# Banded attention: the far keys' exponentials zeroed by GpSimd's select in place of TensorE's mask products

**Profiler page.** The page is one execution under the profiler, slowest core; times in us unless marked ns, Lnnn a source line. Parts: engine busy times, 40 slices in busy tenths (PEclk is TensorE's granted clock), DMA queues, the critical chain, the costliest instruction groups (busy, mean ns, idle before and its releaser), DMA issues. The chain is left out here.

```text
span 2161.9 us, 43072 instructions
## 1 busy us (share of the span) xinstructions
PE 1869.8 (86%) x12279; PEld 1032.0 (48%) x12280; DVE 1322.5 (61%) x3145; ACT 1130.7 (52%) x2578; POOL 557.3 (26%) x545
## 2 busy tenths in 40 slices
PE   3896599999999999999779769999788629998885
PEld 3795123333233233332369655555567515665674
DVE  7455688888788788886355574443331338884411
ACT  2344137777677677777634523333335525666354
POOL 2563000000000000000056425667237420000375
PEclk6898579999899999999979889999899868999998
DMA  4673200000000000000047400000325321110145
GB/s 89 201 226 113 81 12 12 12 16 20 13 13 12 13 13 13 12 12 1 20 155 227 133 1 1 1 1 1 80 68 156 100 87 52 58 47 21 57 149 139
DMA packets 107475, 131.85 MB, mean 61 GB/s; under 512 B 26251, under 2 KB 65803, under 8 KB 107275
## 3 DMA queue, kind: packets, MB, share of 16 engines
q1 hardware_dynamic: 95179, 107.88, 16.3%
q0 software_dynamic: 9984, 20.47, 3.4%
q10 hardware_dynamic: 2112, 1.05, 0.2%
HBM read 107.09 MB, written 21.76 MB: 60 GB/s over the span
## 5 line engine op out<-in xcount | busy, mean ns | idle before, releaser
L1345 DVE TENSOR_REDUCE full_part_max<-ps 128x1 f32<-128x512 f32 x1024 | 635.6, 683 | 105.1 <-PE ps L1234 103.9
L1324 ACT ACTIVATE full_p<-ps 128x512 f32<-128x512 f32 x1024 | 539.0, 602 | 272.2 <-PE ps L1244 269.5
L1234 PE MATMUL ps<-full_ks,full_qs 72*128 72x512 bf16 x1024 | 405.2, 403 | 26.7 <-DMA full_ks<-ones_bf 26.7
L1244 PE MATMUL ps<-full_qs,full_ks 75*128 75x512 bf16 x1024 | 387.1, 388 | 9.2 <-issue 4.8
L1257 PE MATMUL ps<-full_p,full_vh 128*32 128x512 f32 x2048 | 277.6, 614 | 0.8 <-ACT full_p L1324 0.7
L1244 PEld LDWEIGHTS ps<-full_qs,full_ks 75*128 75x128 bf16 x1024 | 98.3, 99 | 316.6 <-ACT full_p L1324 235.0
L1234 PEld LDWEIGHTS ps<-full_ks,full_qs 72*128 72x128 bf16 x1024 | 101.5, 99 | 189.9 <-DVE full_part_max L1345 92.1
L1205 POOL COPY full_vh<-xn 128x128 f32 (+1 forms) x16 | 4.6, 292 | 682.5 <-PE ps L1257 682.4
L1324 ACT ACTIVATE window_p<-ps 128x384 f32<-128x384 f32 (+1 forms) x256 | 113.2, 482 | 91.7 <-PE ps L1225 89.8
L1742 POOL TENSOR_TENSOR wide_total<-wide_total,wide_p 128x512 f32<-128x512 f32 x112 | 143.1, 1277 | 69.5 <-ACT wide_p L1843 59.6
L1843 ACT ACTIVATE wide_p<-ps 128x512 f32<-128x512 f32 x128 | 76.5, 599 | 156.3 <-PE ps L1765 153.4
(11 more groups left out here) (520 smaller groups left out, 3053.1 us busy)
## 6 DMA issues: line engine op xcount, KB each, us to landing
moe0a_experts_w<-in_L_ffn_W SPq DMA_DIRECT2D x78, 256.0 KB
moe0b_experts_w<-in_L_ffn_W SPq DMA_DIRECT2D x78, 256.0 KB
moe1a_experts_w<-in_L_ffn_WuT SPq DMA_DIRECT2D x39, 256.0 KB
moe1b_experts_w<-in_L_ffn_WuT SPq DMA_DIRECT2D x39, 256.0 KB
full_qs<-parts_scratch SPq DMA_DIRECT2D x48, 96.0 KB
full_ks<-parts_scratch SPq DMA_DIRECT2D x16, 288.0 KB
window_qs<-parts_scratch SPq DMA_DIRECT2D x48, 96.0 KB
window_ks<-parts_scratch SPq DMA_DIRECT2D x16, 288.0 KB
```

The source lines that it names most:

```text
L1234: nc.tensor.matmul(bank, qs[t.s][0:ROWS, qt * P:(qt + 1) * P], ks[t.s][0:ROWS, keys], start=True, stop=True).then_inc(max_ready, 1)
L1244: last = nc.tensor.matmul(bank, ks[t.s][:, kt * P:(kt + 1) * P], qs[t.s][:, queries], start=True, stop=not head.MASKED)
L1324: nc.scalar.activation(p[:, ring, p_cols], exp_bank(t, v)[:, 0:queries.stop - queries.start], ACT.Exp, scale=w.scale).then_inc(exp_ready, 1)
L1345: nc.vector.tensor_reduce(part_max[:, u:u + 1], bank, AX.X, ALU.max).then_inc(max_taken, 1)
```

**Timings so far.**

| what | value |
|---|---|
| median of three runs | 2159.36 us (2155.57 to 2175.7) |
| the profiled execution's own time | 2163.67 us |
| its span | 2161.9 us |
| PE busy in the span | 1869.8 us (86%) |
| DVE busy | 1322.5 us (61%) |
| ACT busy | 1130.7 us (52%) |
| POOL busy | 557.3 us (26%) |
| first maxima products of the banded heads | at 1780.6 us |
| last weighting product of the banded heads | at 1970.7 us |
| granted TensorE clock, 1800 to 1960 us | 1.00 |

**Computes.**

```python
def _window_attention(x, w_in, b_in, w_out, b_out):
    ...
    scores = jnp.einsum('btd,ed->bte', x, w_in) + b_in   # split into q, k, v of 16 heads
    ...
    scores = jnp.einsum('bhqd,bhkd->bhqk', q, k) * scale
    diff = idx[:, None] - idx[None, :]
    allowed = jnp.abs(diff) <= WINDOW          # WINDOW = 128
    scores = jnp.where(allowed[None, None, :, :], scores, NEG)
    attn = jax.nn.softmax(scores, axis=-1)
    ctx = jnp.einsum('bhqk,bhkd->bhqd', attn, v)
    ...
    return x + out
```

**Patch.** GpSimd's `affine_select` writes zero over the exponentials outside the band, on the left and right 128 columns of each tile (30 selects a head), and `weigh` waits for GpSimd's semaphore. The mask product is gone. The ring of exponentials has sixteen tiles in place of eight; the late group, the copy and the transpose of the output, and each group of the weighting, come one unit later. VectorE's mask for the maxima stays.

```diff
--- before.py
+++ after.py
@@ -1033,9 +1033,9 @@
     MAX_UNITS = NT
     EXP_UNITS = NT
     PV_GROUPS = NT // 4
-    P_RING, P_COLS, RING = 8, 3 * P, 6
+    P_RING, P_COLS, RING = NT, 3 * P, 6
     MASKED = True
-    LATE_AT, COPY_AT, TURN_AT, NEG_AT = 1, 2, 5, 11
+    LATE_AT, COPY_AT, TURN_AT, NEG_AT = 2, 3, 6, 11
     EARLY, MAX_OVER = 6, 10
 
     @staticmethod
@@ -1050,11 +1050,11 @@
     @staticmethod
     def exp_unit(v):
         tokens, mask = WindowHead.near(v)
-        return v, tokens, mask, mask, v % 8
+        return v, tokens, mask, mask, v
 
     @staticmethod
     def groups_after(v):
-        return max((v - 2) // 4, 0)
+        return max((v - 3) // 4, 0)
 
     @staticmethod
     def exps_before(g):
@@ -1062,7 +1062,7 @@
 
     @staticmethod
     def groups_before(v):
-        return (v - 7) // 4 + 1 if v >= 7 else min((v + 9) // 4, NT // 4 - 1) + 1 - NT // 4
+        return min((v + 1) // 4, NT // 4 - 1) + 1 - NT // 4
 
     @staticmethod
     def group(g):
@@ -1073,7 +1073,7 @@
                 j = i + near
                 if 0 <= j < NT:
                     last = 1 if i + 1 < NT else -1
-                    out.append((q, slice(g * P, (g + 1) * P), j, j % 8, slice((1 - near) * P, (2 - near) * P),
+                    out.append((q, slice(g * P, (g + 1) * P), j, j, slice((1 - near) * P, (2 - near) * P),
                                 near == 0, near == last))
         return out
 
@@ -1105,6 +1105,7 @@
     neg_rows = m.sem(f"{name}_neg_rows")
     scores_ready = m.sem(f"{name}_scores_ready")
     exp_ready = m.sem(f"{name}_exp_ready")
+    cut = m.sem(f"{name}_exp_cut")
     pv_done = m.sem(f"{name}_pv_done")
     out_copied = m.sem(f"{name}_out_copied")
     turned_out = m.sem(f"{name}_turned_out")
@@ -1204,26 +1205,30 @@
                     pool.wait_ge(pv_done, (t.j - (RING - 1)) * G)
                 nc.gpsimd.tensor_copy(vh[:, t.s, :, 0:HD], m.v[:, :, bass.ds(t.j * HD, HD)]).then_inc(v_ready, 1)
 
+            def cut_far(t, v):
+                _, _, _, cols, ring = head.exp_unit(v)
+                pool.wait_ge(exp_ready, t.j * V + (v + 1))
+                if cols.start == 0:
+                    left = p[:, ring, 0:P]
+                    last = nc.gpsimd.affine_select(out=left, in_=left, compare_op=ALU.is_ge, fill=0.0,
+                                                   base=0, pattern=[[1, P]], channel_multiplier=-1)
+                if cols.stop == 3 * P:
+                    right = p[:, ring, 2 * P:]
+                    last = nc.gpsimd.affine_select(out=right, in_=right, compare_op=ALU.is_ge, fill=0.0,
+                                                   base=0, pattern=[[-1, P]], channel_multiplier=1)
+                last.then_inc(cut, 1)
+
             def step(t):
                 if not t.is_at(LAST):
                     copy_v(t.shifted(1))
+                for v in range(V if head.MASKED else 0):
+                    cut_far(t, v)
 
             copy_v(Step(0, 0, RING))
             steps(pool, step)
 
         @block.tensor
         def _(pe):
-            def mask_sides(bank, mask):
-
-                if mask.stop - mask.start == 3 * P:
-                    sides = bank.rearrange("p (i t) -> p i t", t=P)[:, 0:3:2, :]
-                    far = m.far[:].rearrange("p (i t) -> p i t", t=P)[:, 0:3:2, :]
-                elif mask.start == 0:
-                    sides, far = bank[:, 0:P], m.far[:, 0:P]
-                else:
-                    sides, far = bank[:, P:2 * P], m.far[:, 2 * P:]
-                return nc.tensor.matmul(sides, m.ident_bf[:], far, start=False, stop=True)
-
             def take_max(t, u):
                 qt, keys, _ = head.max_unit(u)
                 bank = max_bank(t, u)[:, 0:keys.stop - keys.start]
@@ -1235,24 +1240,21 @@
                                  start=True, stop=True).then_inc(max_ready, 1)
 
             def scores(t, v):
-                kt, queries, mask, _, _ = head.exp_unit(v)
+                kt, queries, _, _, _ = head.exp_unit(v)
                 bank = exp_bank(t, v)[:, 0:queries.stop - queries.start]
                 if v == 0:
                     pe.wait_ge(neg_rows, (t.j + 1) * 16)
                 if not (t.is_at(0) and v < BANKS):
                     pe.wait_ge(exp_ready, t.j * V + (v + 1 - BANKS))
-                last = nc.tensor.matmul(bank, ks[t.s][:, kt * P:(kt + 1) * P], qs[t.s][:, queries],
-                                        start=True, stop=not head.MASKED)
-                if head.MASKED:
-                    last = mask_sides(bank, mask)
-                last.then_inc(scores_ready, 1)
+                nc.tensor.matmul(bank, ks[t.s][:, kt * P:(kt + 1) * P], qs[t.s][:, queries],
+                                 start=True, stop=True).then_inc(scores_ready, 1)
 
             def weigh(t, g):
                 if g == 0:
                     pe.wait_ge(v_ready, t.j + 1)
                     if not t.is_at(0):
                         pe.wait_ge(out_copied, t.j)
-                pe.wait_ge(exp_ready, t.j * V + head.exps_before(g))
+                pe.wait_ge(cut if head.MASKED else exp_ready, t.j * V + head.exps_before(g))
                 for q, cols, kt, ring, p_cols, start, stop in head.group(g):
                     last = nc.tensor.matmul(m.ps[q * VC:(q + 1) * VC, OUT_BANK, cols], vh[:, t.s, kt, :],
                                             p[:, ring, p_cols], start=start, stop=stop)
```

**Predicted.** The prediction took TensorE to bound the banded heads, with VectorE next; allowing for GpSimd's waits, 10.0 us a head. 15 heads x 1.07 = 16 us less, the rest unchanged, gave 2144 us, range 2130 to 2172 us.

**Outcome.** New time over old: 1.0372, so slower.

| | kernel before | changed kernel |
|---|---|---|
| median | 2157.47 us (4 runs) | 2242.78 us (2237.06 to 2247.51, 4 runs) |
| ratio | | 1.0372, 95% interval 1.0342 to 1.0402 |
| span of the profiled execution | 2161.9 us | 2235.3 us |
| mean granted clock over the span | 0.921 | 0.885 |
| start of the first maxima product to start of the last weighting product, banded heads | 1780.6 to 1971.3, 190.7 us | 1770.9 to 2045.8, 274.9 us |

The change made the kernel slower by 3.7%. Nearly all of it lies in the banded heads: 274.9 - 190.7 = 84.2 us, against 85.3 us between the medians.

The account below looks back on a forecast made before the run.

Parts of the forecast that it names:

- TensorE bounds the heads before: Banded heads of the kernel before: TensorE busy 19.95 of 20 us at the full granted clock, VectorE 16.3, ScalarE 13.2.
- The products' removal frees 1.8 us a head: TensorE's queue in banded heads: 16 mask products fewer, 0.11 us each, so 1.8 us a head less, to about 9.3 us.
- 1.07 us is gained since VectorE limits next: Banded heads: VectorE's 9.7 us becomes the next limit; with GpSimd's waits 10.0 us a head, from about 11.07 us.
- VectorE's waiting, put at 0.7 us a head: VectorE in banded heads: waits of four-step negation, transpose and copy, estimated 0.7 us on top of 9.0 us busy.
- The selects run beside the rest, 0.29 us each: GpSimd in banded heads: 30 back-to-back selects, 8.7 us, with the copy 9.0 us a head, beside the other engines' work.
- "The rest of the kernel is unchanged": Everything outside the 15 heads' saving and the last head's drain: no change in time expected.
- room for the selects: Ring of sixteen in banded heads: gives the selects room, a group being issued three units after its last exponential.
- The clock was taken as a constant, 1.00: TensorE in banded heads: priced from a stretch at the full granted clock, with no term for a clock change.
- The way to a slower time that was named, selects 0.44 us apart: GpSimd in banded heads: 13.2 us a head, kernel about 2192 us; slower by over 1% was given 0.12.

**Why the prediction was wrong.**

The main cause of the 85 us is the granted clock of TensorE. In the changed kernel it was at half for most of the banded heads, and a head took 16.93 us on average in place of 11.11: 14 x 5.82 = 81.5 us. It fell all ten times after TensorE, at the full clock, had stood 1.36 us for VectorE's negated maxima. That wait has two main sources, both in the diff: each weighting group was put one unit later, so that one group, 0.86 us of work, came behind the transpose of the maxima instead of ahead of it, and the mask products were gone, so that TensorE came to it earlier still. The selects lengthen it a little: without them it is 1.17 us.

The four corners, all without selects, show that it takes both. With products and old schedule, the kernel before, 2158.52 us and no stand; products alone taken away, 2161.39 us and a stand of 0.33 us; schedule alone made later (with the larger ring), 2172.6 us and 0.88 us (the kernel before took 2161.87 us beside it); both, 2231.65 us and 1.17 us. And the wait is the link: eight idle products put into it, with nothing of the change undone, gave 2159.67 us at a clock of 1.00; the one group issued ahead of the transpose again, with the ring, the selects and the rest of the schedule as changed, gave 2163.72 us. Neither the products' absence nor this order is safe: with the products alone taken away three of ten executions were 27 to 67 us above the median, and with the group issued ahead again three of ten took 2239.78 to 2251.33 us, all six at a lower granted clock over the span than the rest.

The wait alone is not the whole cause. In the changed kernel with the mask products put back TensorE stood 1.06 us in each steady head and 1.17 us ahead of the last transpose, and the clock stayed at 1.00 (2175.1 us). With mask products and selects both out it fell after each of eleven stands of 1.17 or 1.18 us. So the missing products count twice: they lengthen the wait, and a wait as long as one that did no harm beside them was followed by the half clock without them.

Point by point:

- TensorE bounds the heads before: right, 19.95 of 20 us busy at the full clock.
- The products' removal frees 1.8 us a head, of which 1.07 us is gained since VectorE limits next: with the products alone taken away a head took 10.45 to 10.60 us in place of 11.10 at the full clock, so 0.5 to 0.65 us. Right in kind, and nearly twice too large. The mis-sized term is VectorE's waiting, put at 0.7 us a head: there VectorE was busy 17.1 of 20 us, so 9.0 us of a head as predicted, and idle for 1.5 us, 0.4 us of it for the transpose and most of the rest for scores that TensorE hadn't made. And this gain did not reach the median (2161.39 us).
- The selects run beside the rest, 0.29 us each: right, and better than said. They started 0.24 to 0.25 us apart. Their cost is small: with mask products and later schedule both in place, selects in or out is 12.14 against 11.96 us a head; without the products it is 2242.78 against 2231.65 us of the kernel.
- "The rest of the kernel is unchanged", and with it the schedule within the head: this step failed. The diff moves three constants and the groups by one unit, and the prediction read them as room for the selects. It never asked what stands between the moved group and the transpose that did not move. The later schedule alone costs 0.86 us a head and 10.7 us of the kernel (2172.6 against 2161.87 us).
- The clock was taken as a constant, 1.00. This is the larger failure: a stretch at full clock was priced with fewer products in it, and no term asked whether the clock would stay. It cost 5.8 us a head. The way to a slower time that was named, selects 0.44 us apart, didn't happen; the slowdown came another way.

The Trainium skill, "TensorE: Matmul & The Clock Gate", "HAM oscillation — how this bites in real kernels", tells of a matmul kernel whose array waits for a DMA in every tile and falls back to the slow clock each time, and names as the cure a loop order that keeps the array busy. The traces agree in kind: the changed kernel swings between 0.50 and 1.00 once in one to three heads, after a wait for VectorE, and products in the wait hold it at 1.00.

**What to carry to other kernels.**

Work that an engine issues ahead of a wait hides it; when work is moved or removed, list for each wait of that engine what stands ahead of it before and after, the transposes that did not move included. Where TensorE runs at its full clock and one takes products from it, look for the longest stand that this opens: here 1.36 us of standing, in heads that took 11 us before, cost 5.8 us a head. A few idle products put into such a wait are a quick test of whether the clock is the cause.

**What the runs showed of the hardware that was not expected.**

- The length of a stand did not decide alone whether the clock fell. In the changed kernel with the mask products put back a stand of 1.17 us left the clock at 1.00 (one case, ahead of its last transpose; in the steady heads it was 1.06 us), while with mask products and selects both out all eleven stands of 1.17 or 1.18 us were followed by the half clock. What the products around the stand change was not tried further.
- Once at half, the clock came back late: in the changed kernel TensorE was shown busy for the whole of every stretch of 2 us from 1808 to 1822 us, and the granted clock was 0.50 until about 1821.6 us. After the stand that ended at 1858.66 us it stayed at 0.50 until about 1903 us. At the half clock the stand ahead of the transpose is 0.77 us in place of 1.36 us; after the clock rose, the next stand dropped it. Why it rose when it did stays open. It is not only after a stand that it comes late: with the one group ahead of the transpose again it first rose at about 1816 us, 16 us later than in the kernel before.
- GpSimd's selects slow some instructions of VectorE that run beside them. In the changed kernel the product of the maxima with -1 (L1363) took 232 ns on average, where it took 176 before, and the three steps after it 205, 224 and 205 ns against 175; the maxima out of PSUM (556 ns against 552) and the copy out of PSUM (217 ns in both) hardly changed. With the selects taken out, at the same low clock of TensorE, all four steps took 175 ns. The Trainium skill, "SBUF — State Buffer", "🔬 SBUF: two separate sides", says that GpSimd and VectorE share one pair of ports, held for a whole instruction, and that VectorE needs it in a two-port mode or with two inputs from SBUF. The rows agree: the subtraction with two inputs from SBUF is slowed (L1367), and what reads PSUM is not. Two of the slowed steps have one input (L1363 and the cast, L1366); whether they ran in a two-port mode no run shows.
